# A three-layer feature-crossing kernel: another order of products, picks and two loads in its first 16 microseconds

### Which function is being tuned?

```python
B, M, D = 512, 32, 64          # float32; 128 rows per layer
h = x0
for i in range(3):
    H = h.shape[1]             # 32, 64, 64
    Wk = Ws[i].reshape(128, H, M)
    xk = relu(einsum('bhd,bmd,ohm->bod', h, x0, Wk) + bs[i][None, :, None])
    if i != 2:
        outs.append(xk[:, :64]); h = xk[:, 64:]
    else:
        outs.append(xk)
return concatenate([o.sum(axis=-1) for o in outs], axis=1)
```

### What does the change do?

For tile 0 of layer 1 VectorE now makes all four products, then the narrow product, then W1's sum; before, the narrow product and the sum stood behind the first. TensorE, after the first chunk, issues four small matmuls in place of one, then tile 1's picks, and only then waits for W1's sum and does the narrow product. XD1 is loaded ahead of W1T. Tile 2's XD load waits for the narrow product as well, since that is no longer ahead of the last chunk's.

```diff
-WARM, WARM_COLUMNS = (7, 2, 1), 128
+WARM, WARM_COLUMNS = (7, 2, 4), 128
@@ load_xd
                 if t == PICKED:
                     sp.wait_ge(product_ready, 1)
+                    sp.wait_ge(narrow_ready, 1)
@@ the loads
             sp.dma_start(W1[:, :, :], w1).then_inc(w1_loaded, 16)
+            sp.dma_start(XD1, xdup[1, :, :]).then_inc(xd1_loaded, 16)
             sp.dma_start(W1T[:, :, :], w1t).then_inc(w1t_loaded, 16)
-            sp.dma_start(XD1, xdup[1, :, :]).then_inc(xd1_loaded, 16)
@@ VectorE, product(0, 0, 0)
                         last.then_inc(part_ready if c < G - 1 else product_ready, 1)
-                        if c == 0:
-                            narrow(0)
-                            sum_w1()
+                    narrow(0)
+                    sum_w1()
                     return
@@ TensorE, plain
                 for n, c in enumerate(chunks):
+                    if g == (0, 0, 0) and c == 1:
+                        keep_warm(WARM[2])
                     if g in PIECES:
                         sent, count = PIECES[g][c]
                         pe.wait_ge(part_ready if sent else product_ready, count)
                     if g == (0, 0, 0) and c == 1:
-                        keep_warm(WARM[2])
-                        pe.wait_ge(w1_summed, 1)
-                        narrow(0, acc, False)
                         pe.wait_ge(xd1_loaded, 16)
                         pe.wait_ge(product_ready, 1)
                         choose(XD1, 1, range(G))
+                        pe.wait_ge(w1_summed, 1)
+                        narrow(0, acc, False)
```

### What does the profiler show before the change?

How to read it: one execution, slowest core, us unless ns; L and a number is a source line. 1 busy time by engine, 2 the same in 40 slices (tenths; PEclk the granted TensorE clock), 3 DMA queues, 4 the chain that set the end, 5 groups by cost and what they waited for, 6 DMA issues and landing times.

```text
span 237.1 us, 2560 instructions; the slowest of 8 cores (231.9 to 237.1 us)
## 1 busy us (share of the span) xinstructions
PE 229.4 (97%) x847; PEld 157.2 (66%) x847; DVE 212.5 (90%) x119; ACT 179.4 (76%) x274; POOL 188.4 (79%) x64
## 2 busy tenths in 40 slices
PE   8499999999999999999999999999999999999994
PEld 6234345667686777678686768678686768766871
DVE  0545999999999999999999999999999999999941
ACT  0114649798989898998988898998889899859531
POOL 0022665998999999999899999999999999996900
PEclk9959999999999999999999999999999999999999
DMA  6899992703880175003910186005000210001000
GB/s 136 255 266 378 326 303 78 241 0 89 261 359 5 44 265 221 0 0 91 399 46 0 44 258 232 0 0 136 0 0 0 59 34 3 0 0 44 0 6 6
DMA packets 7677, 27.17 MB, mean 115 GB/s; under 512 B 1648, under 2 KB 2032, under 8 KB 6256
## 3 DMA queue, kind: packets, MB, share of 16 engines
q1 hardware_dynamic: 7664, 27.01, 35.9%
HBM read 23.27 MB, written 0.07 MB: 98 GB/s over the span
## 4 chain that ended last, share of the span: by engine, by line
PE 86%; POOL 4%; DMA 3%; issue 2%; ACT 2%; DVE 1%; SPq 1%; DVEq 0%; POOLq 0%; ACTq 0%
PE ACC L731 26%; PE ACC L752 19%; PE ACC L741 18%; PE ACC L745 18%; POOL ZL L524 4%; DMA H<-in_w1t 3%; PE ACC L759 1%; PE ACC L763 1%; ACT ZH L571 1%; PE ZP L710 1%; PE ACC L762 1%; PE HP L713 0%; DVE W L336 0%; DVE S L441 0%; ACT H L611 0%
## 5 line engine op out<-in xcount | busy, mean ns | idle before, releaser
L524 POOL TENSOR_TENSOR ZL<-ZS,ZH 128x2048 fp32r<-128x2048 f32 (+1 forms) x48 | 174.2, 3655 | 13.3 <-ACT ZH L571 12.2
L396 DVE TENSOR_TENSOR ZS<-HP,X 128x2048 f32<-128x2048 f32 x53 | 119.0, 2281 | 0.0
L571 ACT ACTIVATE ZH<-ZS 128x2048 fp32r<-128x2048 f32 (+1 forms) x49 | 74.0, 1522 | 4.9 <-DVE ZS L396 4.8
L741 PE MATMUL ACC<-ZH,WH 128*128 128x512 f32 x195 | 60.8, 424 | 0.0
L752 PE MATMUL ACC<-ZL,WH 128*128 128x512 f32 x195 | 54.1, 390 | 0.3 <-POOL ZL L524 0.3
L745 PE MATMUL ACC<-ZH,WL 128*128 128x512 f32 x195 | 53.9, 389 | 0.0
L741 PEld LDWEIGHTS ACC<-ZH,WH 128*128 128x128 f32 x195 | 36.6, 188 | 11.4 <-issue 3.1
L745 PEld LDWEIGHTS ACC<-ZH,WL 128*128 128x128 f32 x195 | 36.6, 188 | 10.8 <-issue 3.6
L731 PE MATMUL ACC<-ZS,WF 128*128 128x512 f32 x96 | 43.8, 592 | 0.0
L752 PEld LDWEIGHTS ACC<-ZL,WH 128*128 128x128 f32 x195 | 36.5, 188 | 8.3 <-POOL ZL L524 0.7
L426 DVE TENSOR_TENSOR ZL<-ZP,ZH 128x2048 fp32r<-128x2048 f32 x16 | 36.6, 2286 | 0.5 <-ACT ZH L571 0.3
(11 more groups left out here) (52 smaller groups left out, 125.0 us busy)
## 6 DMA issues: line engine op xcount, KB each, us to landing
X<-in_xrows SPq DMA_DIRECT2D x4, 2048.0 KB, 8.0
X<-in_xrows SPq DMA_DIRECT2D x6, 1024.0 KB, 13.5
XD<-in_xdup SPq DMA_DIRECT2D x7, 256.0 KB, 3.0
H<-H SPq DMA_DIRECT2D x14, 128.0 KB, 2.3
H<-H SPq DMA_DIRECT2D x28, 64.0 KB, 2.0
X<-in_w SPq DMA_DIRECT2D x2, 832.0 KB, 18.4
ZN<-in_xnarrow SPq DMA_DIRECT2D x6, 256.0 KB, 3.0
X<-in_xrows SPq DMA_DIRECT2D x1, 1280.0 KB, 19.4
```

The source lines that it names most:

```text
L396: nc.vector.tensor_tensor(ZS[:, m % PSLOTS, :, :], h, x, ALU.mult).then_inc(product_ready, 1)
L524: nc.gpsimd.tensor_tensor(ZL[:, n % LSLOTS, c, :], ZS[:, m % PSLOTS, c, :], ZH[:, n % HSLOTS, c, :], ALU.subtract).then_inc(low_by_pool, 1)
L571: nc.scalar.activation(ZH[:, n % HSLOTS, c, :], src, ACT.Copy).then_inc(high_ready, 1)
L741: nc.tensor.matmul(acc, wh[:, k, :], ZH[:, n % HSLOTS, c, :], start=(first and k == 0), stop=False)
```

### How fast was the old version?

| | |
|---|---|
| time, median of 3 runs | 237.9 us (236.31 to 238.56) |
| time of the profiled execution | 238.89 us |
| its span, the slowest core (2) | 237.1 us |
| spans of cores 0 to 7 | 233.6, 233.4, 237.1, 231.9, 234.0, 233.2, 232.3, 233.4 us |
| their mean granted TensorE clock | 0.992, 1.000, 0.986, 0.999, 0.991, 0.998, 1.000, 1.000 |
| busy on core 2 | PE 97%, DVE 90%, POOL 79%, ACT 76% |
| granted clock 11.5 to 14.0, 14.0 to 16.0, 16.0 to 20.0 us, core 2 | 0.57, 0.50, 0.67 |
| the same on core 1 | 1.00, 1.00, 1.00 |
| PE and DVE busy in 60.0 to 150.0 us, core 2 | 90.00 and 89.50 us |
| XD of tile 2, its issue on core 2 | 12.68 us |
| last load in core 1's chain (tile 1's rows) | issued 8.64 us, landed 20.58 us later |

### Faster or slower?

Run time went down by 0.58%.

| | before | after |
|---|---|---|
| median time of 19 runs each | 237.78 us | 235.71 us |
| lowest to highest | 235.09 to 239.90 | 234.85 to 238.61 |
| ratio, with its 95% interval | | 0.9942 (0.9917 to 0.9967) |
| profiled execution | 238.89 us | 235.66 us |
| its span, the slowest core | 237.1 us (core 2) | 233.9 us (core 0) |

A repetition of the change beside other runs of before gave 0.9903 (0.9860 to 0.9945). The change makes the kernel faster, by 0.3 to 1.4% over the two intervals.

The account below looks back on a forecast made before the run. TensorE and VectorE together were taken to bound the kernel behind its ramp. The slowest core's 237.1 us less 3.7 gives 233.4, with 1.8 beyond the span 235.2; predicted 235.3 us, range 233.9 to 237.4.

Parts of the forecast that it names:

- The clock falls on core 2 because of the stand-still, and will not with the change: TensorE on core 2: standing still 3.0 us gave granted clock 0.5; changed, the picks fill the wait at full clock.
- Layer 2 starts on core 2 near 20.5 us, 5.0 us earlier: Start of layer 2 on core 2: from 25.48 us to about 20.5, 5.0 us earlier, at full clock.
- Core 2 can only come down to the level of the cores that kept their clock, 233.4 us, and the time is 1.8 us above the span: 235.2: Slowest core's span: 237.1 less 3.7 is 233.4 us; with 1.8 us of profiled time beyond the span, 235.2.
- Core 1 could save 1 to 1.7 us in the ramp, and the wait for the rows takes it back: Ramp of core 1: its possible saving of 1 to 1.7 us goes into VectorE's waits for input rows.
- The waits for the input rows set a floor: VectorE on core 1: already waited 0.94 us for tile 0's rows and until 29.84 for tile 1's, limiting the gain.
- The way to no gain: half clock even so, and tile 2's loads in the way: Ramp: W1's copy lands later, narrow product at half clock, tile 2's earlier loads delay rows; time stays at 237.5 us.
- The size: Whole kernel: 235.3 us; chances: faster by over 1% 0.51, within 1% 0.42, slower by over 1% 0.07.

### Why was the prediction right, and where it was not?

The main cause of the measured gain is the clock of TensorE. In the kernel before, TensorE stood still between its work on tile 0's first product and the second product, for 0.68 to 3.01 us, since VectorE made that second product behind W1's sum and the sum waited for W1's transposed copy, which landed at different times on different cores. On the cores where this was 1.59 us or more in the profile (three of eight) the granted clock fell to 0.5, the level of 1.2 GHz, until about 14.7, 14.9 and 18.7 us, and the work behind it took up to twice as long (the narrow product 2.07 us on core 2, 1.12 us on core 1). That agrees with the Trainium skill, "TensorE: Matmul & The Clock Gate", section "What's actually happening", by which the throttled state is the default and activity releases it. Over 18 and 14 executions, cores with the larger loss ended at 236.4 us (by the median), those that kept their clock at 233.1 and 232.4, and the slowest of the eight was one with a loss in 30 of 32. With eight small matmuls put into the hole and nothing else changed, no core of 40 lost its clock and the kernel took 236.62 against 238.24 us (ratio 0.9904). The change fills the hole with four small matmuls and with tile 1's picks: 4 cores of 152 lost clock, and it took 235.71 against 237.78 us (ratio 0.9942, and 0.9903 when repeated).

Point by point:

- *The clock falls on core 2 because of the stand-still, and will not with the change.* Right. Clock 1.00 from 8 us on, picks 1.14 instead of 2.09 us, six passes 2.84 instead of 4.17.
- *Layer 2 starts on core 2 near 20.5 us, 5.0 us earlier.* Nearly right: 20.85, 4.6 us earlier. W1's sum ended at 11.6 us (11.5 had been forecast) and the six passes began at 12.73 (12.5).
- *Core 2 can only come down to the level of the cores that kept their clock, 233.4 us, and the time is 1.8 us above the span: 235.2.* Right in the main: core 2 ended at 232.6 beside core 1's 232.4, and the time of the profiled execution was 1.76 us above its span. But the cores that keep their clock have no one level: in that profile they ended at 231.3 to 233.9 us, and the slowest was core 0, whose VectorE waited 1.10 and 0.89 us in front of products with input rows. The median, 235.71, is 0.4 us above the 235.3 forecast.
- *Core 1 could save 1 to 1.7 us in the ramp, and the wait for the rows takes it back.* This step failed; the term was mis-sized. There was hardly anything to take back: on core 1 layer 2 began 0.29 us sooner, on core 3 it began at 20.15 against 20.19, and the cores that kept their clock had a median span of 232.5 us with the change and 232.4 without in the runs taken side by side (232.8 and 233.1 in the others). What was counted as free was not. On core 1 the stand-still and the single small matmul behind it had held 1.6 us; the four small matmuls in front of the picks take 1.0 of them, and TensorE began on the first product 0.3 us later, as it waited for the load of its weights. On three other cores it was the sum: W1's copy lands later, and VectorE makes three more products before the sum, so that the sum starts at 9.05 to 10.94 us on the eight cores, where it had started at 7.47 to 8.44 on the five cores of before that kept their clock. There the narrow product waited 0.16, 0.79 and 0.85 us for it.
- *The waits for the input rows set a floor.* Right in kind: those for tile 0's second rows were 0.18 to 2.11 us on six cores after, and two cores that were 2.49 us apart behind them were 2.5 us apart at the end. With tile 0's rows put ahead of most of W2, the wait went from seven of eight cores, and on three of them one of 0.9 to 2.0 us stood in front of the product with tile 1's rows.
- *The way to no gain: half clock even so, and tile 2's loads in the way.* The first half came true in few executions: of 19, two had a core with a mean clock of 0.986, and took 238.11 and 238.61 us. In the profile of the change with tile 0's rows put ahead of most of W2 it can be seen: core 0 stood still for 2.29 us until W1's sum was made, its narrow product took 2.07 us, and it ended at 237.1 us. Of the second half no run tells. Tile 2's first load was issued at 9.06 us on core 2 where it had been at 12.68, but on core 3 only 1.2 us sooner (9.51 against 10.70); whether it delays the rows was not tried.
- *The size.* 1.1% was forecast, and slightly more than even odds for over 1%. The ratio is 0.9942, and 0.9903 when repeated: under 1% both times, though the second interval reaches past it, and by the medians it is 0.9 and 1.0%. That the time itself came out so close (235.71 against 235.3 us) is in part luck: the forecast took the span of one core for that of the slowest of eight. The gain was taken from a profile whose slowest core was among the worst of before (238.89 us against a median of 237.78).

What stays open is how much the order brings beyond the filling. It helps to keep the clock: with the order and the swapped loads alone, and no small matmul at all, 11 of 64 cores lost it, where 59 of 144 had before (237.27 against 238.24 us). With four small matmuls it was 8 of 80 cores in the old order and 1 of 40 in the new, too few to tell. In executions in which no core lost its clock, the change took 235.7 and 235.4 us by the median and four small matmuls in the old order 235.6, so beyond the clock hardly a gain of the order can be seen. Eight small matmuls in the old order took 236.62 us, 0.9 to 1.2 us more than the change, but beside other runs of before, and against those the ratio is 0.9904, where the change had 0.9942 and 0.9903.

### What carries over to other kernels?

Where the time is that of the slowest of many cores, look at each core's clock and at what landed late there, not at one core: here a late input, and the half clock behind the hole that it left, together cost 3 to 4 us on one core in five to eight, and every one of 32 executions had a core that lost its clock. Fill such a hole with work that is needed and waits for another input, and keep what must still be waited for short; try eight dummy matmuls first, since they tell whether it is the clock, and then fewer, since they delay the cores that had no long hole. And when a gap is filled, sum up what the filler and the postponed operations add to the cores that had no problem, for they set the floor.

### What did the runs show of the hardware?

- The outcome of a hole is not settled by its length alone. In the profile of before holes of 3.01, 1.65 and 1.59 us cost the clock, 1.40, 1.00, 0.81, 0.68 and 0.68 did not; with the change's small matmuls left out 1.60 us did, and with tile 1's rows loaded behind W1's copy 1.87 us did; with four small matmuls added in the old order 2.35 us did not (its cores all show at least 0.998), nor did 1.91 us in the repetition of the change.
- The same load landed at very different times on cores of one execution. The sum that waits for W1's copy ended its wait at 7.47 us or earlier on one core and at 10.17 us on another in the profile of before.
- At the very start TensorE ran at about half rate on some cores although the trace shows a granted clock of 1.00. Tile 0's narrow pick took 2.08 us on core 4 of the kernel after and on core 4 with eight small matmuls added; on core 1 it took 1.12, and the same instruction for tile 1 took 1.02 on core 4. The first product's passes took 1.58 and 1.66 us there (1.02 to 1.13 on the other cores of the two kernels). Those two cores ended at 233.8 and 234.9 us: the one within 0.1 us of the slowest, the other the slowest.
